# First pass: weight pieces asked for tile by tile, and the broadcast rows loaded at tiles 56 to 60 in place of 20 to 24

## The edit

GpSimd no longer asks for a weight piece as soon as a staging buffer is free. Piece u also waits until a certain tile of x is normalized: tiles 2 to 17 in count for the first sixteen pieces (one piece for each tile), then four more tiles for every three pieces, up to 59 for the last piece. The five row loads move from x tiles 20 to 24 to x tiles 56 to 60. No load, product or buffer is added or left out.

```diff
         def ask(u):
+
+            g.wait_ge(xn1_s, u + 2 if u < 16 else 18 + (u - 16) * 4 // 3)
             src = (wp0_d, wdT_d, wcT_d, wcN_d, wT_d, wrT_d)[u // 8]
             k = u % 8
             if u >= 3:
...
-        g.wait_ge(xn1_s, 2)
         for u in range(48):
             ask(u)
             if u >= 2:
...
             load_x(y, l)
-            if 20 <= l < 25:
-                dst, r = ((A1_bc, 0), (R2, 1), (BC, 1), (bd_bc, 2), (bf_bc, 3))[l - 20]
+            if 56 <= l < 61:
+                dst, r = ((A1_bc, 0), (R2, 1), (BC, 1), (bd_bc, 2), (bf_bc, 3))[l - 56]
                 y.dma_start(out=dst[:, :], in_=rows_d[r:r + 1, :].to_broadcast([128, 1024])).then_inc(row_ld, 16)
```

## What the kernel has to compute

```python
x = x + attn_a(layernorm(x))      # below
x = x + ffn(layernorm(x))         # h @ W.T + b + h @ (up_aux @ (lora_up @ (lora_down @ down_aux))).T
x = x + attn_b(layernorm(x))      # softmax(q k.T / 32) v
x = x + ffn(layernorm(x))

def attn_a(x):                    # x is already normalized
    delta, Bs, Cs, residual = split(x @ W_proj.T, 4)
    delta = softplus(delta @ W_delta.T + b_delta)
    dA = exp(delta * A1) * B1
    dB = cumsum(delta * B1, axis=1)
    uC = sum(x * Cs, axis=1)      # over all 8192 rows
    Csum = sum(Cs, axis=1)        # over all 8192 rows
    return dA * uC + dB * Csum + residual * D
```

## Where the time went without the edit

| | |
|---|---|
| Time, three runs | 3208.3 us median (3202.04 lowest, 3842.92 highest) |
| The profiled execution's own time | 3205.26 us |
| Its span on the slowest core | 3203.7 us (3191.7 to 3203.7 over the cores) |
| TensorE busy, whole span | 3091.6 us, 97% |
| VectorE, ScalarE, GpSimd busy | 48%, 33%, 38% |
| Mean granted TensorE clock of the cores | 0.984 to 0.988 |
| Chain that ended last | TensorE 92%, DMA 2% (nearly all `xr<-x`) |

### Profiler output for the unedited kernel

The page is one execution under the profiler, slowest core; times in us unless marked ns, Lnnn a source line. Parts: engine busy times, 40 slices in busy tenths (PEclk is TensorE's granted clock), DMA queues, the critical chain, the costliest instruction groups (busy, mean ns, idle before and its releaser), DMA issues.

```text
span 3203.7 us, 43190 instructions; the slowest of 8 cores (3191.7 to 3203.7 us)
## 1 busy us (share of the span) xinstructions
PE 3091.6 (97%) x14378; PEld 1389.3 (43%) x14378; DVE 1550.5 (48%) x2248; ACT 1066.8 (33%) x1656; POOL 1219.2 (38%) x969
## 2 busy tenths in 40 slices
PE   7799999999999599999999999999999999999997
PEld 2244444444444244444444444444444444444443
DVE  5446787777774144444433333333333355554553
ACT  4344888888885111111111111111111111111111
POOL 3534888888884100011111111111111254444443
PEclk9899999999999799999999999999999999999999
DMA  9953777666656745456656666556665665666654
GB/s 286 311 205 75 151 161 160 145 142 139 141 123 108 172 100 128 119 137 156 151 136 154 149 163 165 135 148 149 163 164 150 150 149 141 142 141 142 138 137 101
DMA packets 673228, 482.60 MB, mean 151 GB/s; under 512 B 584794, under 2 KB 585050, under 8 KB 673008
## 3 DMA queue, kind: packets, MB, share of 16 engines
q1 hardware_dynamic: 605168, 246.18, 37.6%
q0 software_dynamic: 67840, 233.65, 24.2%
HBM read 234.66 MB, written 109.05 MB: 107 GB/s over the span
## 4 chain that ended last, share of the span: by engine, by line
PE 92%; DMA 2%; SPq 2%; DVE 1%; ACT 1%; issue 1%; POOL 0%; DVEq 0%; ACTq 0%; POOLq 0%
PE PS L608 28%; PE PV L623 28%; PE EP L311 7%; PE PY L512 7%; PE PZ L311 7%; PE PF L311 7%; PE EP L591 3%; DMA xr<-x 2%; PE G L350 2%; SPq L1419 1%; PE rot L350 1%; PE PZ L498 1%; PE PY L516 1%; PE rot L378 1%; PE Mq L591 1%
## 5 line engine op out<-in xcount | busy, mean ns | idle before, releaser
L608 PE MATMUL PS<-KT,qT 128*128 128x512 bf16 x4096 | 908.9, 380 | 9.0 <-ACT P L1152 9.0
L623 PE MATMUL PV<-V,PT 128*128 128x512 bf16 x4096 | 904.9, 379 | 0.0
L608 PEld LDWEIGHTS PS<-KT,qT 128*128 128x128 bf16 x4096 | 401.8, 98 | 495.6 <-issue 15.5
L623 PEld LDWEIGHTS PV<-V,PT 128*128 128x128 bf16 x4096 | 400.5, 98 | 483.5
L896 DVE TENSOR_REDUCE mxs<-PS 128x1 f32<-128x1024 f32 x256 | 313.6, 1225 | 536.3 <-PE PS L608 536.3
L1303 POOL DMA_DIRECT2D sc_z<-zs x96 | 51.7, 539 | 951.3 <-PE PS L608 870.6
L1152 ACT ACTIVATE P<-PS,nb 128x2048 bf16<-128x2048 f32 x128 | 250.0, 1953 | 455.7 <-DVE nb L908 455.6
L1147 ACT ACTIVATE al<-nb,nb 128x1 f32<-128x1 f32 x96 | 28.3, 295 | 885.4 <-DVE nb L911 885.4
L512 PE MATMUL PY<-WrT,xnT 128*128 128x512 bf16 x1024 | 233.8, 382 | 0.0
L311 PE MATMUL PZ<-W_dd,xnT 128*128 128x512 bf16 x1024 | 231.5, 379 | 1.3 <-DVE Cs L818 1.3
L311 PE MATMUL PF<-W_eff,xn2T 128*128 128x512 bf16 x1024 | 231.5, 379 | 0.0
(11 more groups left out here) (169 smaller groups left out, 3450.9 us busy)
## 6 DMA issues: line engine op xcount, KB each, us to landing
xr<-x SPq DMA_DIRECT2D x128, 512.0 KB, 5.0
sc_z<-zs POOLq DMA_DIRECT2D x96, 512.0 KB, 4.5
zl<-sc_z POOLq DMA_DIRECT2D x96, 512.0 KB, 5.8
qT<-sc_qT POOLq DMA_DIRECT2D x128, 256.0 KB, 4.8
sc_x<-x SPq DMA_DIRECT2D x64, 256.0 KB, 3.0
sc_xn<-xn3b SPq DMA_DIRECT2D x128, 128.0 KB, 3.4
V<-sc_xn POOLq DMA_DIRECT2D x64, 256.0 KB, 7.2
x2l<-sc_x POOLq DMA_DIRECT2D x32, 512.0 KB, 6.1
```

The source lines that it names most:

```text
L608: ins = t.matmul(PS[:, b * 512:(b + 1) * 512], qT[m % 3][:, c, :], KT[r % 2][:, 4 * b:4 * b + 4, c, :], start=(c == 0), stop=(c == 7))
L623: ins = t.matmul(PV[:, h * 512:(h + 1) * 512], PT[n % 2][:, j, :], V[r % 2][:, j, h * 512:(h + 1) * 512], start=(j == 0), stop=(j == 15))
```

## Timing with the edit

New time over old: 0.9946, so faster.

| | before | after |
|---|---|---|
| Time, median | 3208.2 us (3202.04 to 3842.92) | 3190.35 us (3186.61 to 3713.78) |
| Ratio, 95% interval | | 0.9946 [0.9926, 0.9966] |
| Profiled execution, span | 3205.26, 3203.7 us | 3189.65, 3188.1 us |
| Column-sum products start, slowest core | 256.27 us | 239.13 us |
| The same, mean of the eight cores | 254.8 us | 237.8 us |

The kernel became 0.54% faster, some 17 us.

The account below looks back on a forecast made before the run. The prediction took the DMA engines to bound the first pass until about 160 us; gains of 15, 5 and 4 us made 24, and 3205 less 24 gave 3181 us, range 3168 to 3204 eight times in ten.

Parts of the forecast that it names:

- What bounds the pass: First pass until about 160 us: DMA engines, 93 to 97% busy, set the pace, not TensorE; worst stretch 80 to 120 us.
- Idle time given back from 80 to 120 us: First pass, TensorE: most of its 17.0 us of idle time in this stretch returns, say 15 us.
- The lower clock in the same stretch: First pass, 80 to 120 us, granted clock 0.79: some 5 us come back for TensorE's lower clock.
- The stretches beside it, 40 to 80 and 120 to 160 us: First pass, TensorE idle 3.3 and 3.0 us there: perhaps 4 us return.
- x crawls behind rows in the same queue: First pass, 80 to 120 us: one x load takes 30.39 us behind five row loads not needed yet; median load 8.7.
- The strongest way to the other side: End of first pass: pieces up to tile 59 collide with rows and last x tiles; gain lost plus 15 us, 3220.
- Early waits stay: Start of first pass: the first sixteen weight pieces still come one for one with x, so waits there remain.
- the 37.1 us that the prediction quoted: First pass: TensorE's time standing in wait for normalized tiles before the change, 37.1 us.

## Afterwards

### Why the prediction was right in kind and too large in size

The measured cause: in the first pass the DMA engines are full from 60 to 120 us (0.98 busy on the slowest core before), and five row loads of 512 KB, first used at about 268 us, were asked for in the middle of it, where x lost the bytes that they took. Moving these five loads alone, with the weights untouched, ended the first pass 15.4 us earlier (mean of eight cores, 254.8 to 239.5 us) and brought the time to 3189.8 us, about that of the whole change (3190.35 us). Pacing the weight pieces alone brought 4.9 us, and on top of the moved rows 1.7. The forecast was a gain of 24 us and a time of 3181 us; the gain was 17.

- **What bounds the pass: right.** The prediction named the DMA engines and the stretch from 80 to 120 us. On the slowest cores TensorE's busy time there went from 22.98 to 35.44 us, while the DMA engines stayed full (0.97 and 1.00).
- **Idle time given back from 80 to 120 us: said 15 of 17.0 us, measured 12.5.** On the slowest core the idle time fell from 17.02 us (40 less 22.98) to 4.56. The 17.0 was also high for a core: over the eight cores the idle time in that stretch was 15.4 us before and is 3.7 after, a gain of 11.7. A term taken from one core carries that core's luck.
- **The lower clock in the same stretch: said 5 us, worked out from the traces 2.4.** A granted clock of 0.79 over these 40 us means 16.8 us at 1.2 GHz, and 0.96 after the change 3.2 us. But TensorE was idle for about half of that time, so only the products that ran at the lower clock count. Before, two tiles' products took 4.64 us at the lower clock instead of 2.55 (98.54 to 103.18 us; a tile takes 1.27 to 1.28 us from 76.49 to 80.31 us), and the 22 products from 109.17 to 114.05 us took 4.88 us instead of 3.05; after, two tiles took 4.08 us (84.15 to 88.23 us). That is 3.9 us lost before and 1.5 after, an estimate from one core of each kernel.
- **The stretches beside it, 40 to 80 and 120 to 160 us: said 4 us, measured 5.4.** From 40 to 80 us the idle time fell from 3.30 to 0.34 us, from 120 to 160 us from 3.01 to 0.52. Over the eight cores the two gave 3.5 us.
- **The term that was missing.** The sum took off nothing for what the moved loads meet later, though the change put 2.6 MB of rows and many weight pieces into the time after 160 us. TensorE's idle time from 160 to 240 us rose from 2.20 to 5.49 us. On the slowest cores the terms as measured, 12.5, 2.4 and 5.4 less 3.3, make 17.0, and the column-sum products start 17.1 us earlier. Followed add by add through the pass on the mean of the cores, the gain stood at 20.7 us at about 174 us (of the kernel before) and ended at 17.0.
- **Where that part went: open in the main.** With the rows behind the last x tile instead of between tiles 56 and 60 the pass ended 1.8 us earlier still; but 0.7 us of that lead stood before the first moved row was asked for, so the rows among the last x tiles cost some 1 us. And 1.7 us were given back with the rows moved and the weights unpaced, 2.3 with the weights paced and the rows early, 2.6 with the rows behind the last tile. What takes those was not isolated.
- **The mechanism, "x crawls behind rows in the same queue": about a quarter right.** With the five rows on ScalarE's queue, so that no x load stood behind one, 11.4 of the 15.4 us remained. With one row left early, the cost was 2.6 us, near a fifth. The price is the bytes: from 40 to 120 us SyncE's queue moved 12.3 MB with the five rows in it and 12.4 without, so x lost what the rows took, 2.6 MB. With the rows away that queue moved x at 155 GB/s (12.4 MB in 80 us) beside the weights; 2.6 MB at that rate are an estimate of 17 us, near the 15.4 measured.
- **The strongest way to the other side** (paced pieces and rows collide at the end and hold the products back, 3220 us) appeared in the trace but not in the time: an x load of 18.99 us stands at 193.74 us. The products after the pass started 17.0 us earlier all the same, and the rows' place there cost some 1 us.
- **Early waits stay, because the first sixteen weight pieces still come one for one with x: right that they stay.** An x load of 11.56 us still stands in the chain at 67.71 us, and TensorE's wait of some 12 us for its very first tile is untouched. That first wait was part of the 37.1 us that the prediction quoted, and should have been taken off: what could be saved was 25.0 us (37.1 less 12.1), of which 11.4 (24.2 less 12.8) are left. The reason given is not shown: with the pieces unpaced that x load was 11.87 us.

The Trainium skill, in its page "DMA: Bandwidth & Descriptors", section "Issuing engines are not separate DMA queues", says that transfers started by ScalarE, SyncE or GpSimd run on the same 16 DMA engines and interleave there, and that using several issuers saves only issue time. The run with the rows on ScalarE's queue agrees in the main (11.4 of 15.4 us remained), but 4.0 us and 0.6 MB of x did come back; whether by issue time (each row load held SyncE's queue for 0.53 to 0.76 us on the slowest core), by the order of the x loads, by a third queue's share or by when the rows were asked for (within 5 us of before on the mean of the cores), no run here tells.

### What to carry to other kernels

Where the DMA engines are full and TensorE waits for what they load, list what is loaded there that is not needed yet. Here each such load cost the critical stream about its bytes at that stream's share of the rate, and moving the loads to where there was slack gave back at most 1.7 us. Moving them to another queue at the same time was not the same: the bytes still had to pass, and a quarter of the price came back. Size the gain on the mean of the cores, take off the wait for the first tile, count a lower clock only for the time in which the engine works, and ask what the moved loads meet where they land.

### What the runs showed of the hardware that was not expected

A load that spreads one row of 4 KB over 128 partitions weighs, where it competes, as its 512 KB of destination do: on ScalarE's queue five such loads moved 2.62 MB (1.59 and 1.03), and on SyncE's queue x lost as much. One such load at tile 20 cost 2.6 us of the pass and five cost 15.4. The granted clock followed the starvation: with TensorE busy 22.98 of 40 us (80 to 120 us) it was 0.79, with 35.44 busy 0.96, and the first tile's three products behind a wait of 11.42 us took 1.44 us instead of 0.82. So a wait in this stretch cost a part of the work behind it as well, some 3.9 us before the change.
